# Forty-eight transposed squares of adj move from attention to the graph attention layer, and the bias pieces are dealt out anew

**Profile.** How to read it: one execution, slowest core, us unless ns; L and a number is a source line. 1 busy time by engine, 2 the same in 40 slices (tenths; PEclk the granted TensorE clock), 3 DMA queues, 4 the chain that set the end, 5 groups by cost and what they waited for, 6 DMA issues and landing times.

```text
span 3030.6 us, 45417 instructions
## 1 busy us (share of the span) xinstructions
PE 2951.2 (97%) x16612; PEld 2181.2 (72%) x16612; DVE 2098.9 (69%) x3607; ACT 1885.9 (62%) x2705; POOL 769.0 (25%) x454
## 2 busy tenths in 40 slices
PE   8999999999999999999998899999999999999998
PEld 5777777777777777777776555555558888788886
DVE  6777777777777877787757977777535555565454
ACT  3677777777777777777775677777653333433332
POOL 2123321233212332133301455545501101000000
PEclk9999999999999999999999999999999999999999
DMA  6556676566755667566636333433179988989882
GB/s 186 158 170 198 198 211 180 170 197 196 216 162 180 199 188 227 156 184 205 189 101 257 124 125 130 148 126 125 32 183 214 214 200 201 221 209 217 199 200 58
DMA packets 412525, 534.42 MB, mean 176 GB/s; under 512 B 39440, under 2 KB 341776, under 8 KB 395920
## 3 DMA queue, kind: packets, MB, share of 16 engines
q1 hardware_dynamic: 387264, 445.00, 52.8%
q10 hardware_dynamic: 18144, 66.07, 7.1%
q0 software_dynamic: 6896, 20.45, 2.3%
HBM read 443.29 MB, written 88.08 MB: 175 GB/s over the span
## 4 chain that ended last, share of the span: by engine, by line
PE 80%; DVE 9%; issue 5%; DMA 3%; ACT 2%; POOL 1%; SPq 1%; DVEq 0%; POOLq 0%; ACTq 0%
PE at_o L609 12%; PE gl_four L1479 12%; PE at_turn L583 9%; PE at_turn L596 7%; PE gl_quad L1532 7%; PE gl_quad L1533 7%; PE gl_quad L1534 7%; PE at_score L583 4%; PE at_score L596 4%; PE gl_quad L1462 3%; DVE at_probs L869 2%; DVE at_bias L820 2%; PE gl_four L1505 2%; PE at_mixed L618 2%; DMA adjT<-at_probs 1%
## 5 line engine op out<-in xcount | busy, mean ns | idle before, releaser
L720 ACT ACTIVATE at_probs<-at_probs,at_minus_max 128x1024 f32<-128x1024 f32 x512 | 581.6, 1139 | 9.7 <-DVE at_minus_max L874 8.8
L869 DVE CUSTOM_DVE_ANT_0 at_probs<-at_turn,at_bias 128x1024 f32<-128x1024 f32 x336 | 407.3, 1212 | 170.2 <-PE at_turn L583 164.0
L506 POOL TENSOR_SCALAR at_masked<-at_bias 128x512 bf16<-128x512 f32 x180 | 378.2, 2116 | 537.7 <-DMA at_bias<-in_adj 405.4
L729 ACT ACTIVATE at_pT<-at_turn 128x1024 f32<-128x1024 f32 x342 | 346.0, 1024 | 235.4 <-PE at_turn L596 235.3
L609 PE MATMUL at_o<-at_pT,at_values 128*64 128x256 f32 x4096 | 470.3, 382 | 0.0
L1479 PE MATMUL gl_four<-gl_early,gl_first_wh 128*128 128x512 f32 x1024 | 462.3, 594 | 4.6 <-ACT gl_early L1604 4.6
L1629 ACT ACTIVATE gl_split<-gl_units 128x1024 fp32r<-128x1024 f32 x256 | 263.8, 1055 | 278.6 <-PE gl_quad L1534 278.6
L1532 PE MATMUL gl_quad<-gl_split,gl_rows_hi 128*128 128x512 f32 x1024 | 402.3, 393 | 5.0 <-DVE gl_split L1817 5.0
L609 PEld LDWEIGHTS at_o<-at_pT,at_values 128*64 128x64 f32 x4096 | 282.4, 137 | 172.8 <-issue 43.2
L583 PE MATMUL at_turn<-at_kT,at_q 128*128 128x512 f32 x1344 | 396.0, 416 | 10.3 <-DVE at_maxima L869 10.3
L1533 PE MATMUL gl_quad<-gl_split,gl_rows_hi 128*128 128x512 f32 x1024 | 398.5, 389 | 0.0
(11 more groups left out here) (135 smaller groups left out, 3871.0 us busy)
## 6 DMA issues: line engine op xcount, KB each, us to landing
gl_units<-adjT SPq DMA_DIRECT2D x512, 256.0 KB, 7.8
at_bias<-in_adj SPq DMA_DIRECT2D x128, 512.0 KB, 6.5
at_probs<-in_adj SPq DMA_DIRECT2D x256, 256.0 KB, 3.7
adjT<-at_probs SPq DMA_DIRECT2D x1024, 64.0 KB, 3.0
gl_first_weights<-in_adj SPq DMA_DIRECT2D x32, 2048.0 KB, 8.2
at_values<-v_heads ACTq DMA_DIRECT2D x126, 512.0 KB, 4.4
gl_early<-x SPq DMA_DIRECT2D x160, 128.0 KB, 2.6
x<-gl_early POOLq DMA_DIRECT2D x64, 128.0 KB, 2.8
```

What stands on the lines that cost most here:

```text
L506: pool.tensor_scalar(masked[:, g % MASKS, :], part, 0.0, MASKED / SCALE, ALU.is_equal, ALU.mult)\
L720: act.activation(part, part, ACT.Exp, bias=minus_max[:, k, t:t + 1], scale=1.0, accum_out=sums[:, k, t, pp:pp + 1]).then_inc(prob_ready, 1)
L729: act.activation(pT[:, j % PT_SLOTS, :], place[:], ACT.Copy).then_inc(pT_ready, 1)
L869: dve.tensor_tensor_reduce(out=ring[:, place_in_ring(u, pp), t, :], in0=place[:], in1=bias[:, t, at], scale=SCALE, scalar=LOWEST, op0=ALU. ...
```

**Old kernel.**

| what | value |
|---|---|
| time, median of 3 runs | 3029.25 us |
| profiled execution: its time, its span | 3032.35 us, 3030.6 us |
| busy share of the span: TensorE, VectorE, ScalarE, GpSimd | 97%, 69%, 62%, 25% |
| turning a block (L889), 256 times | 0.707 us median, 83.5 us of idle before them until a store had left its buffer (51 times) |
| store of a block to adjT, 64 KB each, four to a block | 3.0 us from issue to landing |
| load of a quarter of rows in layer 1, 2048 KB | 8.2 us from issue to landing |
| GpSimd mask of half a piece (L506) | 2.116 us mean |
| VectorE narrow bias half (L820) | 0.746 us median |
| layer 1: one pair to the next, by ScalarE's copies at 1852.80 and 1857.11 us | 4.31 us, ScalarE idle 1.12 us of it |
| TensorE's granted clock from 100 to 1600 us and from 1720 to 2250 us | 1.00 |

**Reference program.**

```python
# first layer: attention with 4 heads of 64, adj as bias and as mask
scores = einsum('hnd,hmd->hnm', qh, kh) * SCALE + graph_bias * adj
scores = where(adj == 0, -1e9, scores)
out = softmax(scores) @ vh            # heads joined, then @ Wout + bout
# second layer: graph attention
e = leaky_relu(e_src[:, None] + e_dst[None, :], 0.2)
h = softmax(where((adj > 0) | eye, e, -9e15), axis=1) @ (x @ W)
# third and fourth layer: degree-normalised products
d = adj.sum(axis=1) ** -0.5
h = (d[:, None] * adj * d[None, :]) @ x @ W.T + b      # the fourth: relu, no b
```

**Change tried.** Six row sets of adj (2 to 7; a set is 512 rows) have 8 of their 32 blocks turned in layer 1, from the last quarter of the rows that layer 1 has loaded anyway, before ScalarE's sum of rows goes over that quarter. Attention turns 208 blocks in place of 256, with at most 14 to a chunk in place of 17: none at (4, 2), (5, 0) and (6, 3). In layer 1, VectorE turns two blocks at each of pairs 3, 5, 6 and 7 of chunks 1 to 6, into two buffers in the place of `xs`, and SyncE stores them between the load of quarter 0 and that of quarter 1 two chunks on. The bias pieces are made at (4,1) (4,2) (4,3) (5,1) (5,2) (5,3) (6,1) (6,2); before, they were at (4,1) (4,3) (5,1) (5,2) (5,3) (6,0) (6,1) (6,2).

```diff
--- before.py
+++ after.py
@@ -175,7 +175,7 @@
     BIAS_LOAD = 12
     HALF = PIECE // 2
     MASKS = 3
-    MAKE_BIAS = {(4, 1): 0, (4, 3): 1, (5, 1): 2, (5, 2): 3, (5, 3): 4, (6, 0): 5, (6, 1): 6, (6, 2): 7}
+    MAKE_BIAS = {(4, 1): (0,), (4, 2): (1,), (4, 3): (2,), (5, 1): (3,), (5, 2): (4,), (5, 3): (5,), (6, 1): (6,), (6, 2): (7,)}
     UNITS = H * CHUNKS
     RUN_TILES = 4
     RUN = RUN_TILES * P
@@ -190,8 +190,11 @@
     SET = 4 * P
     BLOCK_TILES = 4
     BLOCK = BLOCK_TILES * P
-    ROW_BLOCKS = N // P
-    BLOCKS = NT // BLOCK_TILES * ROW_BLOCKS
+    LATE_BLOCKS = 8
+    SET_BLOCKS = N // P
+    ROW_BLOCKS = SET_BLOCKS - LATE_BLOCKS
+    WHOLE_SETS = 2
+    BLOCKS = WHOLE_SETS * LATE_BLOCKS + NT // BLOCK_TILES * ROW_BLOCKS
     BLOCK_PLACES = 4
     SQUARE = 32
     SQUARES = P // SQUARE
@@ -201,7 +204,7 @@
     SCORE_STEP = (0, 2, 5, 7)
     TURN_STEP = (1, 3, 4, 6)
     SIDE_STEPS = 2 * SIDE
-    BLOCKS_AT = {(0, 0): 1, (0, 2): 1, (1, 0): 1, (1, 2): 1, (2, 1): 1, (2, 2): 1, (2, 3): 1, (3, 0): 1, (3, 1): 1, (3, 2): 1, (4, 0): 1, (4, 2): 1, (5, 0): 1, (6, 3): 1, (7, 0): 1, (7, 1): 1, (7, 2): 1}
+    BLOCKS_AT = {(0, 0): 1, (0, 2): 1, (1, 0): 1, (1, 2): 1, (2, 1): 1, (2, 2): 1, (2, 3): 1, (3, 0): 1, (3, 1): 1, (3, 2): 1, (4, 0): 1, (7, 0): 1, (7, 1): 1, (7, 2): 1}
     CHUNK_BLOCKS = sum(BLOCKS_AT.values())
     WIDE = (3, 6)
     NARROW = tuple(i for i in range(BEATS) if i not in WIDE)
@@ -354,7 +357,10 @@
 
         def block_at(b):
 
-            return b // ROW_BLOCKS, b % ROW_BLOCKS
+            if b < WHOLE_SETS * SET_BLOCKS:
+                return b // SET_BLOCKS, b % SET_BLOCKS
+            b -= WHOLE_SETS * SET_BLOCKS
+            return WHOLE_SETS + b // ROW_BLOCKS, b % ROW_BLOCKS
 
         def place_of(g):
 
@@ -959,8 +965,7 @@
                             if half == 1 and h % 2 and not (last and h + 3 >= H):
                                 for e in range(2):
                                     finish_q(*unit_after(c, h, 3), e)
-                        if (side, r) in MAKE_BIAS and not last:
-                            i = MAKE_BIAS[side, r]
+                        for i in () if last else MAKE_BIAS.get((side, r), ()):
                             if i in WIDE:
                                 make_wide_bias(c + 1, i)
                             else:
@@ -1007,6 +1012,10 @@
     RUNS = 2 * CHUNKS
     Y_LOAD = 5
     XS_RING = 4
+    BLOCK_KEYS = P // SQUARE
+    LATE_BLOCKS = 8
+    WHOLE_SETS = 2
+    LATE_AT = {3: (0, 1), 5: (2, 3), 6: (4, 5), 7: (6, 7)}
     HALF_BIG = QUARTERS * CT * QC
     adj_tiles, w1_rows, w2_rows, w3_rows = tiles_of(adj), tiles_of(W1), tiles_of(W2), tiles_of(W3)
     old_tiles = [tiles_of(x1), tiles_of(x2), tiles_of(x3)]
@@ -1058,6 +1067,7 @@
         outT = view(early, 2048, DH, CN)
         y = view(early, 3072, CT, D)
         xs = view(early, 4096, XS_RING, D)
+        turned_squares = early[:, 4096:4096 + 2 * CN].rearrange("p (b k t i) -> p b k t i", b=2, k=BLOCK_KEYS, t=CT)
 
 
 
@@ -1123,6 +1133,7 @@
         tiles_loaded = [sp.sem(f"tiles_loaded{n}") for n in range(SETS)]
         hi3_ready, lo3_ready = sp.sem("hi3_ready"), sp.sem("lo3_ready")
         multiplied3, projected = sp.sem("multiplied3"), sp.sem("projected")
+        late_turned, late_stored = sp.sem("late_turned"), [sp.sem(f"late_stored{k}") for k in range(2)]
         outT_ready = [sp.sem(f"outT_ready{i}") for i in range(DH)]
         xs_loaded = [sp.sem(f"xs_loaded{i}") for i in range(XS_RING)]
         last_projected, last_added, last_stored = sp.sem("last_projected"), sp.sem("last_added"), sp.sem("last_stored")
@@ -1255,6 +1266,19 @@
                 sync.dma_start(weight[:, c % 2, n, :, :], adj_tiles[:, c * CT:(c + 1) * CT, n * QC:(n + 1) * QC])\
                     .then_inc(adj_loaded[c % 2 * QUARTERS + n], 16)
 
+            def store_late(c, k):
+
+                b = LATE_BLOCKS * (c + 1 - WHOLE_SETS) + k
+                n = N // P - LATE_BLOCKS + k
+                sync.wait_ge(late_turned, b + 1)
+                to = adjT.rearrange("j (s k r) -> j s k r", k=CN // SQUARE, r=CN)
+                at = n * BLOCK_KEYS % (CN // SQUARE)
+                for g in range(SQUARES):
+                    rows = slice(g * CT * SQUARE, (g + 1) * CT * SQUARE)
+                    sync.dma_start(to[:, (c + 1) * (N // CN) + n * P // CN, at:at + BLOCK_KEYS, rows],
+                                   turned_squares[g * SQUARE:(g + 1) * SQUARE, b % 2, :, :, :].rearrange("j k t i -> j k (t i)"))\
+                        .then_inc(late_stored[b % 2], 16)
+
             def load_set(r, n):
                 if r == 0:
                     sync.wait_ge(turned1, PAIRS * (CHUNKS - 1) + QP * (n // 2 + 1))
@@ -1298,6 +1322,11 @@
                         load_y(0, c)
                     if c + 2 < CHUNKS:
                         load_adj(c + 2, n)
+                    if n == 0 and c + 1 >= WHOLE_SETS:
+                        for k in range(LATE_BLOCKS):
+                            store_late(c, k)
+            for stored_late in late_stored:
+                sync.wait_ge(stored_late, 16 * SQUARES * LATE_BLOCKS * (CHUNKS - WHOLE_SETS) // 2)
             for m in range(13):
                 load_row_tile(1, m)
             load_set(0, 0)
@@ -1582,6 +1611,8 @@
                 c, n, t = item(e)
                 if t == 0:
                     act.wait_ge(adj_loaded[c % 2 * QUARTERS + n], 16 * (c // 2 + 1))
+                if c >= WHOLE_SETS and n == QUARTERS - 1 and t == 0:
+                    act.wait_ge(late_turned, LATE_BLOCKS * (c + 1 - WHOLE_SETS))
                 part = weight[:, c % 2, n, t, :]
                 act.activation(part, part, ACT.Copy, accum_out=row_part[:, c * CT + t, n:n + 1]).then_inc(row_added, 1)
 
@@ -1772,6 +1803,16 @@
                                          scalar=minus_src[:, c * CT + t:c * CT + t + 1],
                                          in1=part, op0=ALU.max, op1=ALU.add).then_inc(logit_ready, 1)
 
+            def turn_late(c, k):
+
+                b = LATE_BLOCKS * (c + 1 - WHOLE_SETS) + k
+                n = QUARTERS - 1
+                dve.wait_ge(adj_loaded[(c + 1) % 2 * QUARTERS + n], 16 * ((c + 1) // 2 + 1))
+                wait(dve, late_stored[b % 2], 16 * SQUARES * (b // 2))
+                block = weight[:, (c + 1) % 2, n, :, k * P:(k + 1) * P]
+                dve.transpose(turned_squares[:, b % 2, :, :, :], block.rearrange("p t (k i) -> p k t i", i=SQUARE))\
+                   .then_inc(late_turned, 1)
+
             def invert_sums(c):
                 dve.wait_ge(weight_ready, ITEMS * (c + 1))
                 wait(dve, y_ready, c)
@@ -1924,6 +1965,9 @@
                     masks(e - 1)
                     read_max(e - 2)
                     logits(e - 3)
+                    if WHOLE_SETS <= c + 1 < CHUNKS:
+                        for k in LATE_AT.get(pair, ()):
+                            turn_late(c, k)
                     if pair == 4 and c:
                         add_out(c - 1)
                     if pair == 7 and c:
```

**Predicted.** TensorE was taken to set the pace in attention, with at most 22.2 us to win. The terms summed as 3029.25 - 14.7 - 2 + 3 = 3015.5 us; predicted 3016 us, range 3008 to 3027.

**Outcome.** Faster: a run takes 0.71% less time than it did.

The changed kernel takes 3008.89 us, the median of 4 runs (3007.68 to 3009.67); the kernel before takes 3029.46 us beside it (3028.38 to 3033.88, 4 runs). The ratio is 0.9929, with a 95% interval of 0.9912 to 0.9946: 20.6 us less. By its own median the time lies in the range of 3008 to 3027 us; taken as the ratio times the 3029.25 us that the prediction started from, it is 3007.7 us, just under the range.

A forecast was written before the change was run, and what follows sets the result against it.

The forecast's parts named there:

- TensorE's waits bound the gain: In attention TensorE is busy 1,477.77 of 1,500 us and sets the pace, so at most 22.2 us can be won.
- the place was the first beat of side 6: There a bias piece of 1.76 us sits between two VectorE reads of scores; TensorE stands 0.98 us until the second ends.
- the price of one wait: At the first beat of side 6 in attention: 15 chunks by 0.98 us of TensorE wait, 14.7 us won.
- the 48 turnings in layer 1: Eight turnings in each of 6 chunks, 34 us of VectorE; cost 0 to 2 us a chunk, taken as 0.5, 3 us in all.
- the eighth turning 2 us late for ScalarE: In layer 1, the eighth turning comes some 2 us after ScalarE wants it in its ninth pair, against 1.1 us idle per pair.
- the 3.0 us that was taken over from attention: A store of this kind took 3.0 us to land; in layer 1 two buffers serve eight turnings.
- the irregular rest: TensorE's attention idle beyond the regular waits, 22.2 - 14.7 = 7.5 us; a quarter of it, about 2 us, is won.
- 2.5 us removed against a wait of 0.98 us: Between side 5's opening read and the late one, 1.76 us of bias and 0.71 us turning go, so the wait should go.

**Why the prediction had the cause right and the gain too small.**

**The main cause.** Attention works in 16 chunks of 32 beats, eight sides of four beats each, and in 15 of them VectorE also makes the bias of the next chunk, in eight pieces. VectorE read one piece of scores, made a bias piece of 1.76 us, and then read the piece of scores whose place TensorE needed next, in the first beat of side 6. TensorE stood still there once a chunk, 15 times 0.98 us. The new dealing makes that piece one beat earlier, before scores that VectorE has to wait for anyway. With the new dealing alone the kernel took 3010.64 us against 3029.53 us, 18.9 us less, where the whole change gained 20.6 us; with the turnings moved alone it took 3028.61 us and kept all 15 waits. With only this one piece put back into its beat the changed kernel went from 3008.89 to 3021.56 us, and a wait of 0.52 us stood in 15 chunks.

**Right: TensorE's waits bound the gain, and the place was the first beat of side 6.** The prediction said that the wait there should go, and it went in all 15 chunks. It also took TensorE's 22.2 us of idle in attention as the most that could be won; by the price of a wait that follows, idle time shown is no such ceiling.

**Mis-sized: the price of one wait.** The prediction took 0.98 us, the idle that the row shows, times 15 = 14.7 us. The starts show more. Here are VectorE's read, piece and read in the kernel before, and TensorE's transposes and the scores behind them:

```profile
644.51 1.22 DVE L869 CUSTOM_DVE_ANT_0 at_probs<-at_score,at_bias 128x1024 f32<-128x1024 f32 x1
645.66 1.77 DVE L820 SCALAR_TENSOR_TENSOR at_bias<-at_bias,at_gain,at_masked 128x512 f32<-128x512 f32 x2
647.47 1.23 DVE L869 CUSTOM_DVE_ANT_0 at_probs<-at_turn,at_bias 128x1024 f32<-128x1024 f32 x1
...
646.73 1.04 PE L596 MATMUL at_turn<-all_ident,at_probs 128*128 128x128 f32 x8
648.75 1.20 PE L583 MATMUL at_turn<-at_kT,at_q 128*128 128x512 f32 x4 [0.98 <-DVE at_maxima L869]
```

From the start of the transposes to the start of the scores it is 2.02 us; in the changed kernel it is 0.79 us (640.64 to 641.43 us). A wait therefore cost 1.23 us: the 0.98 us of idle and 0.25 us of overlap, since groups that follow without a wait start before the modelled end of the group ahead (0.79 us behind a group shown as 1.04 us). 15 x 1.23 = 18.5 us, which is 3.8 us more than the sum had, and close to the 18.9 us of the new dealing alone. The kernel with one piece put back bears the price out: its wait is shown as 0.52 us, costs 0.76 us from start to start, and 15 x 0.76 = 11.4 us is nearer to the 12.7 us measured than 15 x 0.52 = 7.8 us. The Trainium skill, Perfetto Trace Analysis, section "Tensor Engine Instruction (MATMUL, LD_WEIGHTS)", says that the end of a TensorE instruction is estimated from its size and not observed. The trace agrees: the steps from start to start are 0.25 us shorter than the durations shown.

**Mis-sized: layer 1.** The prediction took 3 us for the 48 turnings in layer 1, 0.5 us a chunk, fearing the eighth turning 2 us late for ScalarE. Layer 1 took 572.6 us after and 572.9 us before, so they cost nothing that shows. Between profiled executions it varies by more: from the start of its first product (L1479, in the changed kernel L1508) to the end of its last it took 571.1, 571.2 and 572.7 us in the three kernels that turn blocks there, and 571.3 and 572.7 us in the two that do not. The waits of layer 1, first in the kernel before, then in the changed one:

```profile
DVE gl_first_weights L1175 <- ACT gl_first_weights L1586: 62.7, 39, 3.2
```

```profile
DVE gl_first_weights L1186 <- ACT gl_first_weights L1617: 24.1, 18, 2.9
DVE gl_early L1813 <- DMA adjT<-gl_early: 10.4, 12, 2.0
ACT gl_first_weights L1617 <- DVE gl_early L1813: 1.3, 3, 0.7
```

The turnings (L1813) fell largely into time in which VectorE had waited for ScalarE: 62.7 us before, 24.1 us after. They waited for their stores for 10.4 us in all (12 times), ScalarE waited for them for 1.3 us in all (3 times), and TensorE never. The stores landed in 1.8 us (median) and not in the 3.0 us that was taken over from attention. This term was 3.3 us too dear. The two together, 3.8 + 3.3 = 7.1 us, are the gap between the sum's 13.7 us of gain and the measured 20.6 us, to within 0.2 us.

**Right in size, weak in ground: the irregular rest.** 2 us were taken for it, a quarter of 7.5 us and by no mechanism, so that it came out is luck. The prediction had read 16 waits as one a chunk; 15 are the regular ones of 0.98 us, the sixteenth is the long one of 2.49 us. Of 20.6 us, 18.5 are the regular waits, which leaves 2.1. One profiled execution of the kernel before had two long ones, 2.49 us at 817.85 us and 1.33 us at 1102.92 us, each behind a turning that waited 2.62 and 3.83 us for its store. Between 105 and 1560 us the kernel with the new dealing and all turnings in attention had none over 0.52 us in its profiled execution, and the changed kernel with the one piece put back had one of 1.30 us, so these come and go. Which part of the 2.1 us is the moved turnings' is open. The move alone gained 0.9 us, and its interval includes no change (ratio 0.9988 to 1.0006). On top of the new dealing it gained 1.8 us (3010.64 to 3008.89 us, four runs each that do not overlap, but of two rounds), while attention took 1493.1 and 1492.9 us in the two profiled executions (from the first transposes after 100 us to TensorE's last product), so attention does not show it.

**Wrong in the argument: 2.5 us removed against a wait of 0.98 us.** The prediction added the piece (1.76 us) and the turning (0.71 us) and held the sum against the wait. The turning's share was worth nothing: with the turnings moved alone all 15 waits stayed at 0.98 us. VectorE waits for TensorE at the scores behind it, for 0.57 us once the turning is gone, and work taken out ahead of such a wait only makes it longer. What counts is the stretch from the last read that waited, or nearly waited, for TensorE to the read that TensorE waits for: scores ready, read, piece, read. Of this only the piece could go. With the piece put back at 1.41 us the stretch is still too long, and although VectorE then stood idle for 2.12 us ahead of it, TensorE waited 0.52 us.

**What to carry to other kernels.**

Where two engines hand work to and fro, find the last point before the wait at which the late engine was itself waiting; here only work between that point and the wait was worth moving, and work in a hole ahead of it was free. Price a TensorE wait from start to start of the same two groups, with and without the wait, not by its row of idle time. Before paying for a new home for work (48 turnings, extra semaphores and stores), try the re-ordering alone: here it was one line and nine tenths of the gain (18.9 of 20.6 us).

**What the runs showed of the hardware.**

A VectorE bias half of 128 x 512 takes 0.73 to 0.75 us, unless a GpSimd mask runs during the whole of it. In the five profiled executions the 600 halves that no mask covered, or one covered in part, took 0.73 to 0.75 us each; the 300 that masks covered from end to end took 0.92 us at the median and up to 1.10 us. The piece of two halves took 1.41 us at 642.97 us and 1.77 us at 645.66 us in the kernel before. GpSimd's masks began between the two, as its timeline shows (start, duration, engine):

```profile
637.34 4.68 POOL L506 TENSOR_SCALAR at_masked<-at_bias 128x512 bf16<-128x512 f32 x2 [2.27 <-DVE at_bias L820]
643.80 6.28 POOL L506 TENSOR_SCALAR at_masked<-at_bias 128x512 bf16<-128x512 f32 x3 [1.78 <-DVE at_bias L820]
```

The piece that was late thus fell into a burst of masks and was 0.36 us longer; the put-back piece, begun at 642.24 us while GpSimd was idle until 643.07 us, took 1.41 us. No run took the masks away, so the cause is read from the overlap and not shown by an experiment. The Trainium skill, GPSIMD Engine Reference, section "1. Specifications", says that GpSimd shares its SBUF interfaces with VectorE and names instructions with two SBUF inputs among those that contend, as the bias instruction is; the trace agrees by the 0.92 us under masks against 0.73 to 0.75 us without, as far as overlap can show it.
